# Two-layer relational graph convolution on one core: scale loads, the inverse-count store and the residual loads in other places, the last relation's sums at other steps

## The diff under test

The 40 scale loads are issued 10 per relation, one behind every second gather, in the gathers of relations 3 to 6 (before: 5 per relation there and 20 among the gathers of relation 0). The store of inv_table goes from behind y store 3 of matrix 4 to behind its last y store. The sums of the last relation stand at steps 3 + 14 t // 9 in layer 1 (3, 4, 6, 7, 9, 10, 12, 13, 15, 17; before 5, 6, 7, 9, 10, 12, 13, 15, 16, 18) and at 3 + 10 t // 9 in layer 2 (3, 4, 5, 6, 7, 8, 9, 10, 11, 13; before 4, 5, 6, 7, 8, 10, 11, 12, 13, 15). The residual loads go from GpSimd's queue to SyncE's, between the y stores of the first matrix of layer 2's relations from step 5 on, the last two behind them. GpSimd's wait for the stores of h then stands ahead of the gathers of relation 0 in layer 2.

```diff
--- before.py
+++ after.py
@@ -63,7 +63,6 @@
     OVERS = THIRD + T
     NSPLIT = 4
     NRAW = 5
-    AHEAD = 2
     assert PLAIN % NSPLIT == 0 and all(n * T % NRAW == 0 for n in TILES)
     STEPS = 2 * T
     BANKS = 4
@@ -300,8 +299,8 @@
             return actions
 
         def last_sums(g):
-            first, steps = (5, 13) if g < R else (4, 11)
-            return lambda s: [("sum", g, R - 1, t) for t in range(T) if s == first + steps * t // (T - 1)]
+            steps = 14 if g < R else 10
+            return lambda s: [("sum", g, R - 1, t) for t in range(T) if s == 3 + steps * t // (T - 1)]
 
         def sums_behind(g, s):
             return sum(len(last_sums(g)(n)) for n in range(s))
@@ -355,10 +354,6 @@
             def relation(q, yc, r):
                 for s in range(STEPS):
                     store_y(yc, r, s)
-                    if isinstance(q, int) and q == TABLE_END and s == 3:
-                        sp.wait_ge(flags_counted, 1)
-                        sp.dma_start(inv_table.rearrange("(p k) o -> p (k o)", p=P), inv_count[:])\
-                            .then_inc(inv_stored, 16)
                     if s == 8:
                         load_unit(q + 1, 0)
                     if s == 14:
@@ -369,6 +364,9 @@
                     sp.wait_ge(transposed, 2 * (t - 1))
                 sp.dma_start(x_rows[0:ROWS[t], t % 2, :],
                              x[t * NT:t * NT + ROWS[t], :]).then_inc(x_loaded[t % 2], 16)
+
+            def load_residual(t):
+                sp.dma_start(acc[0:ROWS[t], t, :], x[t * NT:t * NT + ROWS[t], :]).then_inc(residual_loaded[t], 16)
 
             load_unit(0, 0)
             sp.wait_ge(x_cleared, 1)
@@ -398,6 +396,8 @@
             for q in range(1, ROOT1):
                 relation(q, q, q + 1)
                 if q == TABLE_END:
+                    sp.wait_ge(flags_counted, 1)
+                    sp.dma_start(inv_table.rearrange("(p k) o -> p (k o)", p=P), inv_count[:]).then_inc(inv_stored, 16)
                     sp.wait_ge(bucket_added, 2 + T)
                     sp.dma_start(bias[:], b2.rearrange("(o n) -> o n", o=1).to_broadcast([P, D]))\
                         .then_inc(bias_loaded, 16)
@@ -412,10 +412,17 @@
 
             for s in range(STEPS):
                 store_y(R - 1, 1, s)
+                if s == 5:
+                    sp.wait_ge(transposed, 6 * T)
+                    sp.wait_ge(h_stored, 16 * T)
+                if s >= 5 and s % 2:
+                    load_residual((s - 5) // 2)
                 if s == 8:
                     load_unit(MEAN1 + 2, 0)
                 if s == 14:
                     load_unit(MEAN1 + 2, 1)
+            for t in range(T - 2, T):
+                load_residual(t)
             with sp.Fori(2, R - 1) as r:
                 relation(r + MEAN1, stored_before(1, r), r)
             relation(ROOT2 - 1, stored_before(1, R - 1), R - 1)
@@ -487,11 +494,12 @@
 
             def gather_relation(g, r, written=R, scales=range(0)):
 
-                gathers = tiles(g) * T
-                for i in range(gathers):
+                scales = iter(scales)
+                for i in range(tiles(g) * T):
                     gather_tile(g, r, i, written)
-                    for n in scales[i * len(scales) // gathers:(i + 1) * len(scales) // gathers]:
-                        load_scale(n)
+                    if i % 2:
+                        for n in islice(scales, 1):
+                            load_scale(n)
 
             def list_spilled():
 
@@ -543,30 +551,22 @@
                 if r == 3:
                     pool.wait_ge(scale_indexed, 1)
                     pool.wait_ge(inv_stored, 16)
-                gather_relation(r - 1, r, r + 1, range(T // 2 * (r - 3), T // 2 * (r - 2)) if r >= 3 else range(0))
+                gather_relation(r - 1, r, r + 1, range(T * (r - 3), T * (r - 2)) if r >= 3 else range(0))
             pool.wait_ge(x_copied, 16)
-            gather_relation(R - 2, 0, 1, range(2 * T, T * BLOCKS))
+            gather_relation(R - 2, 0, 1)
             gather_spilled(0, R - 1)
             wait_y(0, R - 1)
             gather_relation(R - 1, R - 1)
 
 
-            def load_residual(t):
-                pool.dma_start(acc[0:ROWS[t], t, :], x[t * NT:t * NT + ROWS[t], :]).then_inc(residual_loaded[t], 16)
-
             pool.wait_ge(bias_loaded, 32)
-            pool.wait_ge(transposed, 6 * T)
-            pool.wait_ge(h_stored, 16 * T)
-            for t in range(AHEAD):
-                load_residual(t)
             for t in range(T):
-                if t + AHEAD < T:
-                    load_residual(t + AHEAD)
                 pool.wait_ge(residual_loaded[t], 16)
                 pool.tensor_tensor(acc[:, t, :], acc[:, t, :], bias[:], ALU.add).then_inc(x_biased, 1)
             for r in range(1, R - 1):
                 wait_y(1, r)
                 gather_relation(r + R - 1, r)
+            pool.wait_ge(h_stored, 16 * T)
             gather_relation(2 * R - 2, 0)
             gather_spilled(1, 2 * R - 1)
             wait_y(1, R - 1)
```

## The program it belongs to

```python
# N = 1250 nodes, D = 768, E = 21250 edges (src, dst, etype), R = 8 relations, all f32
def rgcn_conv(x, src, dst, etype, W, root, b):
    seg = dst * R + etype
    sums = segment_sum(x[src], seg, num_segments=N * R)
    cnt = segment_sum(ones(E), seg, num_segments=N * R)
    mean = (sums / maximum(cnt, 1)[:, None]).reshape(N, R, D)
    return einsum('nri,rio->no', mean, W) + x @ root + b

h = relu(rgcn_conv(x, src, dst, etype, W1, root1, b1))
out = layernorm(x + rgcn_conv(h, src, dst, etype, W2, root2, b2))
```

## The kernel as it stood

| what | value |
|---|---|
| median of three runs | 1562.87 us |
| profiled execution, its own time | 1566.36 us |
| its span | 1564.6 us |
| TensorE matmul busy | 1483.0 us (95%) |
| VectorE busy | 1024.6 us (65%) |
| GpSimd busy | 637.8 us (41%) |
| ScalarE busy | 569.9 us (36%) |
| one gather instruction on GpSimd, mean of 380 | 1315 ns |
| one gather, issue to landing, median | 5.4 us |

### Its profile

The page is one execution under the profiler, slowest core; times in us unless marked ns, Lnnn a source line. Parts: engine busy times, 40 slices in busy tenths (PEclk is TensorE's granted clock), DMA queues, the critical chain, the costliest instruction groups (busy, mean ns, idle before and its releaser), DMA issues.

```text
span 1564.6 us, 23671 instructions
## 1 busy us (share of the span) xinstructions
PE 1483.0 (95%) x9014; PEld 1456.8 (93%) x9014; DVE 1024.6 (65%) x1601; ACT 569.9 (36%) x818; POOL 637.8 (41%) x465
## 2 busy tenths in 40 slices
PE   5999998999999999987988999999999999999995
PEld 5999998989999999976988999999999999999985
DVE  6899989967777776465882035454545445449797
ACT  3222111124444444154462234343333434417551
POOL 1121112136667666284640542424242524316460
PEclk9999999999999999999999999999999999999998
DMA  5353221247777776144443755556564646526353
GB/s 163 117 186 127 73 83 36 71 135 257 233 239 236 236 247 216 55 117 146 113 111 137 230 180 194 181 179 193 168 199 160 207 152 217 183 58 197 94 143 116
DMA packets 102140, 249.71 MB, mean 160 GB/s; under 512 B 12727, under 2 KB 75878, under 8 KB 101986
## 3 DMA queue, kind: packets, MB, share of 16 engines
q0 software_dynamic: 32480, 135.65, 28.5%
q1 hardware_dynamic: 69570, 112.85, 21.6%
HBM read 204.47 MB, written 65.49 MB: 173 GB/s over the span
## 4 chain that ended last, share of the span: by engine, by line
PE 62%; DVE 20%; DMA 8%; issue 4%; POOL 3%; ACT 2%; SPq 0%; ACTq 0%; DVEq 0%
PE prod L725 49%; PE agg L752 11%; DMA raw<-y,bucket_index 4%; DVE slot_hot L1209 3%; DMA x_rows<-in_x 2%; DVE g_low L980 2%; DVE ranks L1164 2%; DVE ranks L1159 2%; POOL raw L475 2%; DVE keyed L1217 2%; DVE dst_hot L1210 1%; DMA y<-y_stage 1%; DVE ranks L1151 1%; DVE g_low L983 1%; PE prod L716 1%
## 5 line engine op out<-in xcount | busy, mean ns | idle before, releaser
L725 PE MATMUL prod<-w_high,h_high 128*128 128x384 f32 x2160 | 734.0, 340 | 4.2 <-issue 2.8
L725 PE MATMUL prod<-w_low,h_high 128*128 128x384 f32 x2160 | 728.8, 337 | 2.6 <-issue 2.6
L475 POOL DMA_INDIRECT raw<-y,bucket_index x380 | 499.8, 1315 | 560.9 <-DVE g_low L983 320.8
L725 PE MATMUL prod<-w_high,h_low 128*128 128x384 f32 x2160 | 728.2, 337 | 0.0
L983 DVE TENSOR_TENSOR g_low<-raw,g_high 128x768 fp32r<-128x768 f32 x280 | 259.1, 956 | 321.3 <-ACT g_high L596 319.7
L725 PEld LDWEIGHTS prod<-w_high,h_high 128*128 128x128 f32 x2160 | 411.1, 190 | 5.1 <-issue 3.3
L725 PEld LDWEIGHTS prod<-w_low,h_high 128*128 128x128 f32 x2160 | 410.5, 190 | 2.9 <-issue 2.9
L725 PEld LDWEIGHTS prod<-w_high,h_low 128*128 128x128 f32 x2160 | 410.2, 190 | 0.0
L629 ACT ACTIVATE y_stage<-prod 128x384 f32<-128x384 f32 x280 | 137.8, 493 | 710.2 <-PE prod L725 670.7
L596 ACT ACTIVATE g_high<-raw 128x768 fp32r<-128x768 f32 x300 | 240.7, 839 | 133.7 <-PE agg L752 71.9
L752 PE MATMUL agg<-g_high,one_hot 128*128 128x384 f32 x760 | 202.4, 347 | 23.4 <-DVE g_low L983 10.5
(11 more groups left out here) (139 smaller groups left out, 778.9 us busy)
## 6 DMA issues: line engine op xcount, KB each, us to landing
y<-y_stage SPq DMA_DIRECT2D x280, 187.5 KB
w_raw<-in_w_all SPq DMA_DIRECT2D x36, 1152.0 KB, 8.1
raw<-y,bucket_index POOLq DMA_INDIRECT x380, 5.4
x_rows<-in_x SPq DMA_DIRECT2D x10, 375.0 KB
y<-in_x SPq DMA_DIRECT2D x1, 3750.0 KB, 15.2
y<-acc SPq DMA_DIRECT2D x10, 375.0 KB
acc<-in_x POOLq DMA_DIRECT2D x10, 375.0 KB, 6.3
out<-acc SPq DMA_DIRECT2D x10, 375.0 KB
```

Source lines behind the costliest of these rows:

```text
L475: pool.indirect_dma_start(raw[:, i % NRAW, :], None, y[0:written * N, :], bass.IndirectOffsetOnAxis(ap=bucket_index[:, at_column:at_column ...
L725: mm = pe.matmul(prod[:, bank, 0:HALF], left[:, k, t * P:(t + 1) * P], right[:, h, k, :], start=(k == 0 and left is h_high and right is w_ ...
```

## A guess before measuring

Three places were taken to decide, TensorE being hardly idle elsewhere. The terms -18 - 5 - 2 + 11 + 2 + 2 gave -10 us, so 1553 us, between 1541 and 1563, with chance 0.75 of faster.

## On the chip

The edit cost 1.5% of the run time.

The changed kernel takes 1587.47 us, median of four runs (1578.78 to 1591.24), against 1562.78 us before: a ratio of 1.0149 (95% interval 1.0102 to 1.0196), slower by about 23 us by this ratio, and by 24.7 us between the two medians. Forecast was 1553 us.

A forecast was written before the change was run, and what follows sets the result against it.

The forecast's parts named there:

- The root matrix: Root stage of layer 1: left with only gathers and no scale loads, it should lose 18 us.
- The residual loads: Opening of layer 2: last loads behind the last y store, first gather some 6 us later, perhaps 4 slack: 2 us lost.
- The late store: Relation 3's first gathers wait for the inv_table store queued behind all y stores of that matrix: 11 us lost.
- The doubled scale loads: Relations 3 to 6: twice the scale loads leave GpSimd about TensorE's 4.5 us per bucket: 2 us lost.
- The earlier sums: Closing stages: TensorE reaches the first prepared bucket earlier, gaining 5 us in layer 1 and 2 us in layer 2.
- The strongest rival: From relation 3 GpSimd never gets ahead: 0.5 us more per some 35 buckets, 15 us store, near 1572; slower 0.12.

## Looking back

### Why the prediction was wrong

Forecast was 1553 us, faster; measured was 1587.5 us, ratio 1.0149, slower. The main cause of the slower time is the move of the residual loads: with them alone put back on GpSimd's queue the kernel takes 1565.8 us, ratio 1.0005, so they cost 22.5 us. What remains of the change about cancels: taking the scale loads out of the root matrix of layer 1 gains 18 us there, and the late store of the inverse counts and the doubled scale loads lose 20 to 23 us in the matrices with two relations each.

- **The root matrix: right.** The forecast took the difference between the same stage of layer 1, with 20 scale loads among its gathers (77.9 us), and of layer 2, without (59.7 us), as the gain, 18 us. From the first product of the root matrix to that of the closing matrix the time fell from 112.2 to 94.3 us, by 18.0. In every kernel with the loads moved this stage takes 92.8 to 94.9 us; with the late store alone added to the kernel before it takes 112.7.

- **The residual loads: this term failed.** It was put at 2 us: the loads and bias additions behind the last y store would make the first gather of layer 2 some 6 us later, with perhaps 4 us of slack. The opening of layer 2, from the first product of its first relation matrix to the seventh step of the next, went from 85.2 to 105.0 us, TensorE resting 19.3 us before its first bucket. Counted from the stage's first product, the first gather came at 82.3 us instead of 63.8: 18.5 us later, not 6. The forecast had the order of the instructions right and put at nothing that SyncE's queue is behind when the last loads are issued to it: one of the last three took 13.75 us to land. The slack was mis-sized too: before, the first low part was ready 0.7 us before TensorE asked for it. In the changed kernel TensorE asked 5.4 us earlier (909.90 against 915.35 us), 2.9 of them from the stages before and 2.5 because its granted clock on the way there was 1.00 instead of 0.96.

  Why the queue was behind: the changed kernel moved 123 to 148 GB/s there at a third of the DMA engines' time, and 375 KB (384,000 bytes) at 128 GB/s are 3.0 us, which is about how far apart the last additions stand (915.45, 918.39, 921.34). Each y store carries 187.5 KB, by this rate an estimated 1.5 us, and comes every 3.1 us; a residual load at every second step adds an estimated 1.5 us per step, and the weight loads come on top, which leaves no room. With the loads left on SyncE at the same steps, but each cut in 112 and 13 rows, one of the last three landed in 4.76 us, the first gather came at 69.5 us and the kernel took 1573.0 us. That run changes only how the transfer is split, so 14 of the 22.5 us are the narrow transfer of 125 rows, and not the order in the queue. With the loads issued by GpSimd at the same steps, where they use more DMA engines as well, it was 4.75 us, 69.2 us and 1573.3 us. Both runs have the first gather 5.4 to 5.7 us later than before, which is the 6 us of the forecast. The other 8 us of the 22.5 are what is left when the split is set right, and go with the later position of the loads and additions; 5 to 6 us of them are seen in this stage.

  The Trainium skill, "DMA: Bandwidth & Descriptors", section "Why a DMA increments its semaphore by 16 and not by 1", states that a DMA issued by SyncE is spread over the largest number of engines, at most 16, that divides the slowest dimension on both sides, and that some direct copies of GpSimd go over all 16 regardless. By that rule 125 rows give an estimate of 5 engines, and 112 rows of 16. The trace agrees: 5 of 16 is 0.31, where 0.33 was measured for 125 rows, and the split loads reach 9 tenths and 384 GB/s.

- **The late store: right in kind, near in size with some luck.** It was put at 11 us, all of it the wait: the first gather of relation 3 stands behind a store that is queued behind all y stores. Alone, in the kernel before, the late store costs 13 us (ratio 1.0083) and lengthens the two-relation matrices by 13.9 us. But the bucket behind it began only 8.6 us later there, and 5.2 us more were lost behind that bucket, which the forecast had left out. In the changed kernel the first gather waited 16.5 us and the store took 5.2 us to land.

- **The doubled scale loads: the direction right, the size not.** 2 us were forecast, on the ground that GpSimd's time per bucket would about equal TensorE's 4.5 us. With the store and the residual loads put back, the doubled loads alone keep the two-relation matrices at 302.0 us instead of 292.2; with every second one left out they take 291.0. With GpSimd filling scratch memory in the place of those left out, which moves nothing by DMA, they take 306.9, so GpSimd's time is enough to cost this. TensorE was busy 174.6 of 182 us with one load per two gathers and 182.0 with one per four, though GpSimd still waited 18.2 of these 182 us for VectorE: an average that fits was too slow here. That GpSimd is at most five tiles ahead, and that single instructions take 1.5 to 2.7 us instead of 1.0, is a likely reason, which no run shows by itself. Together the late store and the doubled loads cost 20 us in the changed kernel where 13 were forecast.

- **The earlier sums: no gain to be seen.** 5 us in layer 1 and 2 us in layer 2 were forecast, since TensorE reached the first prepared bucket late. It does reach it earlier: counted from the closing matrix's first product, ScalarE's second group of tiles began at 16.9 instead of 22.5 us. The closing matrix fell from 114.9 to 112.7 us, but it also takes 112.3 us in the kernel with only the late store, which has the old steps. In layer 2 everything from the closing matrix's first product to the end takes 108.4 us, before 108.3. Behind the first bucket the chain still runs gather, ScalarE, VectorE, sum, bucket after bucket, and nothing in the change touches that pace. The forecast counted an earlier start and left out that a later link sets the end.

- **The strongest rival** of the forecast was a GpSimd that never gets ahead again, 15 us for the late store and half a us in each of 35 buckets, near 1572 us. The two-relation matrices bear out a part of it, 20 us of these 32. It missed the main loss, in a stage where the forecast had looked at the order of the instructions and not at what the transfers share.

With the residual loads and the store of the inverse counts put back, and the scale loads and sums left where the change has them, the kernel takes 1552.9 us, ratio 0.9918: the change had a gain in it of 0.8%.

What stays open: against that kernel, leaving out every second scale load shortened the two-relation matrices by 11 us, but the whole by only 3 us (1550.1 against 1552.9 us). In the profiled executions 4 of the 11 us were lost at the opening of layer 2, and the one with all loads was 3.4 us above its kernel's median, so the doubled loads' own cost is known only to some us. That stage took 86.8 to 91.4 us in the kernels whose residual loads were issued early by GpSimd, and 85.2 before; what sets it within this range was not tested.

### What to carry to other kernels

When a transfer moves to another engine's queue, take its landing time from transfers of the same shape on that queue, add up the bytes that the queue carries in the stage, and compare the rate with what the queue reaches there (here 128 GB/s with 125 rows, up to 384 with 112). Adding work to an engine that feeds the bottleneck through a short ring can cost before its average time reaches the bottleneck's (here with a tenth of its time still spent waiting): look for how much it waits for its consumer, and how that wait shrinks. Before an earlier start is counted as a gain, find a row which shows that what follows it will move as well.

### What the runs showed of the hardware

- Transfers of 125 rows issued by SyncE kept the DMA engines a third busy at 123 to 148 GB/s; the same bytes as 112 and 13 rows reached 384 GB/s on the same queue, and the time to landing of one of the last three loads fell from 13.75 to 4.76 us.
- A gather of 4 bytes per partition costs GpSimd as much as one of 3 KB: in the changed kernel scale loads took 1.29 us on average (0.99 to 2.74) and the row gathers 1.28 us, each with 0.3 us of issue.
- After the 19.3 us rest TensorE ran its next matmuls at the lower of its two clock levels (1.2 GHz; the granted clock from 929.2 to 933 us was 0.50): 0.53 us each instead of 0.33. The first 18 products took 4.17 us instead of 3.12, with the clock back at the higher level (2.4 GHz) after about half of them.
